# A macaron block (gated FFN, Taylor attention, gated FFN) with its five engine orders rewritten, its gate product padded to 128 rows and its bias product first

## What was changed

The lists of all five engines' tasks are written in another order (SyncE's stays). In TensorE's step, tasks with 32-column tiles stand next to each other (`values, sums, values, gate_hidden, sums`), `gate_scores` stands among other tasks, and the lags of the layers differ: the attention's later tasks run one sequence later, the layer OUT one to two sequences later than before. `th`, the weights of the gate product, gets 128 rows instead of 64, of which VectorE clears the lower 64 once, and the product runs over all 128 rows. `moments`, `rstd` and `shift` get one copy for each sequence instead of three. `path_biases` and `bias_rows` move to the start. The lists of ScalarE, VectorE and GpSimd follow TensorE's; of these the diff below shows GpSimd's step alone, and of the tail nothing.

```diff
--- before.py
+++ after.py
-        moments = per_layer("moments", 3, [P, NT, 2])
-        rstd = per_layer("rstd", 3, [P, NT])
-        shift = per_layer("shift", 3, [P, NT])
+        moments = per_layer("moments", NSEQ, [P, NT, 2])
+        rstd = per_layer("rstd", NSEQ, [P, NT])
+        shift = per_layer("shift", NSEQ, [P, NT])
-        th = per_layer("th", 2, [NT * DM, P])
+        th = per_layer("th", 2, [P, P])
...
             def gate_scores(n, f):
                 await_drained(pe, "th", f, n)
                 g_, done = fill(pe, "sc", f, n)
-                rows = slice(0, DM * NT)
-                pe.matmul(g_[:, 0:PATHS * NT], th[f][n % 2][:, :], wo2[rows, :], start=True, stop=True)\
-                    .then_inc(done, 1)
+                if f == IN and n == 0:
+                    pe.wait_ge(padding_ready, 1)
+                pe.matmul(g_[:, 0:PATHS * NT], th[f][n % 2][:, :], wo2, start=True, stop=True).then_inc(done, 1)
...
             def front():
+                path_biases()
                 transpose_in(0, IN)
                 transpose_in(1, IN)
-                path_biases()
                 gate_hidden(0, IN)
                 gate_scores(0, IN)
                 path_hidden(0, IN, 0)
+                path_hidden(0, IN, 1)
                 gate_hidden(1, IN)
-                path_hidden(0, IN, 1)
                 transpose_hidden(0, IN, 0)
                 transpose_hidden(0, IN, 1)
                 gate_scores(1, IN)
@@ -411,101 +412,129 @@
                 path_hidden(1, IN, 1)
                 gate_hidden(2, IN)
                 transpose_hidden(1, IN, 0)
+                gate_scores(2, IN)
                 transpose_hidden(1, IN, 1)
-                gate_scores(2, IN)
                 path_hidden(2, IN, 0)
+                transpose_in(3, IN)
                 path_out(1, IN)
-                transpose_in(3, IN)
                 path_hidden(2, IN, 1)
+                gate_hidden(3, IN)
+                transpose_hidden(2, IN, 0)
 
             def step(k):
-                only(gate_scores, k - 4, OUT)
+                only(gate_scores, k + 3, IN)
+                only(project_v, k - 1, 1)
+                only(project, k - 1, 0)
+                only(sums, k - 2, 0)
+                only(values, k - 2, 0)
+                only(transpose_hidden, k - 6, OUT, 0)
+                only(transpose_hidden, k + 2, IN, 1)
+                only(project_v, k - 1, 2)
+                only(project, k - 1, 1)
+                only(spread_den, k - 3, 0)
+                only(transpose_hidden, k - 6, OUT, 1)
+                only(path_hidden, k + 3, IN, 0)
+                only(scores, k - 2, 3)
+                only(transpose_in, k + 4, IN)
+                only(values, k - 2, 1)
+                only(sums, k - 2, 1)
+                only(values, k - 2, 2)
+                only(gate_hidden, k - 5, OUT)
+                only(sums, k - 2, 2)
+                only(scores, k - 1, 0)
+                only(spread_den, k - 3, 1)
+                only(path_hidden, k + 3, IN, 1)
+                only(path_out, k - 6, OUT)
+                only(path_out, k + 2, IN)
+                only(gate_scores, k - 5, OUT)
+                only(values, k - 2, 3)
+                only(gate_hidden, k + 4, IN)
+                only(sums, k - 2, 3)
+                only(scores, k - 1, 1)
                 only(transpose_seq, k)
-                only(sums, k - 2, 3)
-                only(transpose_hidden, k + 2, IN, 0)
-                only(scores, k - 1, 1)
-                only(gate_hidden, k + 3, IN)
-                only(path_hidden, k - 4, OUT, 0)
-                only(project_v, k - 1, 2)
-                only(project, k, 0)
-                only(path_hidden, k - 4, OUT, 1)
+                only(transpose_in, k - 4, OUT)
+                only(path_hidden, k - 5, OUT, 0)
+                only(project_out, k - 3)
                 only(project_v, k - 1, 3)
-                only(transpose_hidden, k - 4, OUT, 0)
-                only(values, k - 2, 3)
-                only(transpose_hidden, k - 4, OUT, 1)
+                only(path_hidden, k - 5, OUT, 1)
+                only(transpose_hidden, k + 3, IN, 0)
+                only(project_v, k, 0)
                 only(scores, k - 1, 2)
-                only(transpose_hidden, k + 2, IN, 1)
-                only(sums, k - 1, 0)
-                only(spread_den, k - 2, 0)
-                only(project_v, k, 0)
-                only(values, k - 1, 0)
-                only(gate_scores, k + 3, IN)
-                only(project, k, 1)
-                only(path_out, k - 4, OUT)
-                only(scores, k - 1, 3)
-                only(path_out, k + 2, IN)
-                only(path_hidden, k + 3, IN, 0)
-                only(values, k - 1, 1)
-                only(spread_den, k - 2, 1)
-                only(transpose_in, k - 3, OUT)
-                only(sums, k - 1, 1)
-                only(transpose_in, k + 4, IN)
-                only(scores, k, 0)
-                only(project_out, k - 2)
-                only(gate_hidden, k - 3, OUT)
-                only(path_hidden, k + 3, IN, 1)
-                only(sums, k - 1, 2)
-                only(values, k - 1, 2)
-                only(project_v, k, 1)
 
...
             def step(k):
+                only(sum_keys, k - 2, 2)
+                only(input_scaling, k + 5, IN)
+                only(residual, k - 6, OUT)
+                only(input_scaling, k - 4, OUT)
+                only(output_scaling, k + 1, IN)
+                only(sum_keys, k - 2, 3)
+                only(residual, k + 1, IN)
+                only(sum_keys, k - 1, 0)
+                only(output_scaling, k - 6, OUT)
+                only(cut_inverse, k - 2)
                 only(sum_keys, k - 1, 1)
-                only(sum_keys, k - 1, 2)
                 only(seq_scaling, k + 1)
-                only(output_scaling, k - 4, OUT)
-                only(sum_keys, k - 1, 3)
-                only(residual, k + 2, IN)
-                only(output_scaling, k + 2, IN)
-                only(residual, k - 2, OUT)
-                only(input_scaling, k + 5, IN)
-                only(sum_keys, k, 0)
-                only(input_scaling, k - 2, OUT)
-                only(cut_inverse, k - 1)
 
...
             def tanh(n, f):
                 g_, done = take(act, "th", f, n)
                 rows = slice(0, DM * NT)
-                act.activation(th[f][n % 2][:, :], g_[rows, 0:P], ACT.Tanh, bias=bo1[rows, 0:1]).then_inc(done, 1)
+                act.activation(th[f][n % 2][rows, :], g_[rows, 0:P], ACT.Tanh, bias=bo1[rows, 0:1]).then_inc(done, 1)
...
+            for layer in th:
+                for tile in layer:
+                    ins = dve.memset(tile[NT * DM:, :], 0.0)
+            ins.then_inc(padding_ready, 1)
...
             def front():
                 norm_in_statistics(0, IN)
+                bias_rows()
                 norm_in_statistics(1, IN)
                 norm_in_statistics(2, IN)
+                norm_in_statistics(3, IN)
                 side_taps(0, IN)
-                bias_rows()
-                norm_in_statistics(3, IN)
                 side_taps(1, IN)
                 choose_path(0, IN)
                 mask_hidden(0, IN, 0)
...
```

More of the change, by code:

```diff
@@ L137, in macaron @@
         eps_ready = sem("eps_ready")
+        padding_ready = sem("padding_ready")
         cut_ready = sem("cut_ready")
@@ L458, in step @@
-                only(values, k - 1, 2)
-                only(project_v, k, 1)
-            def tail():
-                gate_scores(4, OUT)
-                path_hidden(4, OUT, 0)
+            def tail():
+                transpose_hidden(2, OUT, 0)
+                sums(6, 0)
+                gate_hidden(3, OUT)
+                values(6, 0)
+                project(7, 0)
+                spread_den(5, 0)
+                scores(6, 3)
+                project(7, 1)
+                gate_scores(3, OUT)
+                values(6, 1)
+                sums(6, 1)
+                scores(7, 0)
+                sums(6, 2)
+                values(6, 2)
+                project_v(7, 1)
+                path_hidden(3, OUT, 0)
+                spread_den(5, 1)
@@ L464, in tail @@
                 sums(6, 3)
                 project_v(7, 2)
+                transpose_in(4, OUT)
                 scores(7, 1)
-                transpose_hidden(4, OUT, 0)
-                path_hidden(4, OUT, 1)
+                project_v(7, 3)
+                transpose_hidden(2, OUT, 1)
+                project_out(5)
+                path_out(2, OUT)
+                transpose_hidden(3, OUT, 0)
                 values(6, 3)
+                gate_hidden(4, OUT)
+                scores(7, 2)
@@ L470, in tail @@
                 sums(7, 0)
-                project_v(7, 3)
-                scores(7, 2)
+                path_hidden(3, OUT, 1)
                 spread_den(6, 0)
                 values(7, 0)
+                gate_scores(4, OUT)
+                transpose_hidden(3, OUT, 1)
```

(274 more changed lines are left out.)

## What the kernel has to compute

```python
x = x + 0.5 * ffn(layernorm(x))     # layer IN
x = x + attention(layernorm(x))
x = x + 0.5 * ffn(layernorm(x))     # layer OUT, same weights

def ffn(x):                          # 9 paths, DM = 32
    xm = k0 * x[s-1] + k1 * x[s] + k2 * x[s+1]
    h = einsum('sd,pdm->spm', xm, W1) + b1
    paths = einsum('spm,pmd->spd', h, W2) + b2
    scores = tanh(xm @ Wo1 + bo1) @ Wo2 + bo2
    best = paths[argmax(scores)]     # one path for each row
    return layernorm(x + best) * gamma + beta

def attention(x):                    # 16 heads, FEAT 16, HEAD_DIM 64, causal
    # the 2nd-order Taylor features give 1 + s + s*s/2 for each pair of rows
    num, den = masked(1 + s + s*s/2) @ v, its row sums
    return (num / (den + 1e-12)) @ Wo.T
```

## The kernel as it stood

| what | value |
|---|---|
| time, median of 3 (range) | 279.19 us (277.78 to 279.79) |
| profiled execution: its own time | 277.97 us |
| profiled execution: span of its trace | 276.2 us |
| TensorE (PE) busy | 251.2 us, 91% |
| TensorE weight loads (PEld) busy | 171.6 us, 62% |
| VectorE (DVE) busy | 177.2 us, 64% |
| ScalarE (ACT) busy | 164.8 us, 60% |
| GpSimd (POOL) busy | 133.2 us, 48% |
| chain of waits that ended last | PE 75%, POOL 9%, DVE 9%, issue 3%, ACT 2% |
| PE busy in 40 slices, tenths | 0598879999999999999999999999999998999782 |
| granted TensorE clock in 40 slices, tenths | 9999999999999999999999999999999999999978 |

### Its profile

The page is one execution under the profiler, slowest core; times in us unless marked ns, Lnnn a source line. Parts: engine busy times, 40 slices in busy tenths (PEclk is TensorE's granted clock), DMA queues, the critical chain, the costliest instruction groups (busy, mean ns, idle before and its releaser), DMA issues.

```text
span 276.2 us, 6944 instructions
## 1 busy us (share of the span) xinstructions
PE 251.2 (91%) x2710; PEld 171.6 (62%) x2710; DVE 177.2 (64%) x465; ACT 164.8 (60%) x314; POOL 133.2 (48%) x247
## 2 busy tenths in 40 slices
PE   0598879999999999999999999999999998999782
PEld 0266644756676577566766678667666854867671
DVE  2359656774767386567777559666664764787574
ACT  2333759777864985486628764878387647542310
POOL 4612677359245944173345455456374339451412
PEclk9999999999999999999999999999999999999978
DMA  7600000000000000000000000000000000000001
GB/s 240 216 0 1 4 1 0 2 2 2 0 4 2 0 2 2 0 2 1 2 21 1 4 2 19 2 2 0 21 2 1 2 21 0 4 2 0 21 19 38
DMA packets 5023, 4.63 MB, mean 17 GB/s; under 512 B 256, under 2 KB 4480, under 8 KB 4992
## 3 DMA queue, kind: packets, MB, share of 16 engines
q1 hardware_dynamic: 4416, 2.62, 3.2%
q10 hardware_dynamic: 576, 1.57, 1.5%
HBM read 3.14 MB, written 1.05 MB: 15 GB/s over the span
## 4 chain that ended last, share of the span: by engine, by line
PE 75%; POOL 9%; DVE 9%; issue 3%; ACT 2%; DMA 1%; POOLq 0%; DVEq 0%
PE G L356 15%; PE G L392 11%; PE G L326 9%; PE S L339 8%; PE G L293 6%; PE Dn L370 6%; PE G L275 5%; PE G L317 5%; PE G L282 4%; PE G L380 2%; POOL shift L568 2%; POOL rstd L563 2%; PE G L269 1%; PE G L252 1%; PE G L261 1%
## 5 line engine op out<-in xcount | busy, mean ns | idle before, releaser
L625 POOL TENSOR_TENSOR A<-A 128x512 f32<-128x512 f32 x32 | 41.1, 1287 | 72.2 <-ACT A L751 52.7
L742 ACT ACTIVATE A<-S 128x768 f32<-128x768 f32 x64 | 48.1, 806 | 5.3 <-PE S L339 5.3
L356 PE MATMUL G<-A,V 128*32 128x256 f32 (+1 forms) x1024 | 48.6, 328 | 0.1
L973 DVE SCALAR_TENSOR_TENSOR A<-A,causal 128x1024 f32<-128x1024 f32 x32 | 39.8, 1243 | 7.9 <-ACT A L742 7.6
L356 PEld LDWEIGHTS G<-A,V 128*32 128x32 f32 x1024 | 30.1, 110 | 22.4 <-issue 9.5
L985 DVE TENSOR_TENSOR yT<-num,G 128x1024 f32<-128x1024 f32 x16 | 19.5, 1220 | 29.1 <-PE G L380 29.1
L691 ACT ACTIVATE num<-G 128x512 f32<-128x512 f32 x32 | 19.1, 595 | 31.4 <-PE G L356 31.4
L326 PE MATMUL G<-wvT,xaT 128*128 128x512 f32 x64 | 34.0, 614 | 0.0
L392 PE MATMUL G<-woT,yT 128*128 128x128 f32 x256 | 30.6, 278 | 0.0
L339 PE MATMUL S<-qs,ks 32*128 32x128 f32 (+1 forms) x512 | 29.9, 347 | 0.6 <-ACT A L742 0.6
L392 PEld LDWEIGHTS G<-woT,yT 128*128 128x128 f32 x256 | 29.2, 192 | 0.8
(11 more groups left out here) (84 smaller groups left out, 375.6 us busy)
## 6 DMA issues: line engine op xcount, KB each, us to landing
out_dram<-x_out SPq DMA_DIRECT2D x8, 128.0 KB, 1.8
x_in<-in_x_dram SPq DMA_DIRECT2D x1, 640.0 KB, 9.3
second<-in_second_dram ACTq DMA_DIRECT2D x1, 589.5 KB, 4.7
woT<-in_wo_dram SPq DMA_DIRECT2D x1, 512.0 KB, 9.9
wvT<-in_wv_dram ACTq DMA_DIRECT2D x1, 512.0 KB, 8.6
x_in<-in_x_dram SPq DMA_DIRECT2D x1, 256.0 KB, 4.9
wqk<-in_wqk_dram ACTq DMA_DIRECT2D x1, 256.0 KB, 7.5
first<-in_first_dram ACTq DMA_DIRECT2D x1, 176.5 KB, 3.0
```

Source lines behind the costliest of these rows:

```text
L356: mm = pe.matmul(g_[HALF * j:HALF * (j + 1), L * e + P * key:L * (e + 1)], V[n % NX][:, key, col:col + HALF], a[:, 1:3, j, :] if key == 0 ...
L625: pool.tensor_tensor(a[:, 3, :, :], a[:, 2, :, :], a[:, 0, :, :], ALU.add).then_inc(sum_ready, 1)
L742: act.activation(a[:, 0:3, pair_, :].rearrange("p b h q -> p h b q"), S[:, pair_, 0:3 * P].rearrange("p h (b q) -> p h b q", q=P), ACT.Squ ...
L973: dve.scalar_tensor_tensor(v, v, 1.0, wide, ALU.add, ALU.mult).then_inc(masked, 1)
```

## Timing with the edit

Change in run time: -4.9%.

| | before | after |
|---|---|---|
| time, median (range) | 279.26 us (277.78 to 279.79, 4 runs) | 265.35 us (264.44 to 266.27, 4 runs) |
| ratio to before | | 0.9509, 95% interval 0.9463 to 0.9554 |
| span of the trace | 276.2 us | 264.5 us |
| TensorE busy | 251.2 us | 241.7 us |
| TensorE idle (span less busy) | 25.0 us | 22.8 us |

The account below looks back on a forecast made before the run. The prediction took TensorE's list as the bound in the steps: 279.2 us, less 15 for fewer changes of tile and the gate product, plus 3.5 of idling at the start, about 267.5 us, 8 times in 10 between 259.5 and 275.5.

Parts of the forecast that it names:

- The mechanism: In the steps TensorE never stops, so the time its list needs counts; fewer changes of tile shorten it.
- the 0.13 us that the prediction read from the sums: Price of one change of tile on TensorE: eight sums take 0.58 us before a full tile, 0.45 before values.
- the 0.1 that it took: Price in us for one change of tile on TensorE, taken as the mean of entering and leaving.
- about 120 would go: Changes of tile removed from TensorE's list over the program, at 0.1 us each: 12 us gained.
- 28 to 12: Changes of tile in one TensorE step: about 28 in the old order, 12 in the new.
- 3 us of its own: Gain from 16 gate products of 18 columns on TensorE, run as full tiles among full tiles.
- 0.12 us between full tiles: Estimated time the gate product holds TensorE as a full tile among full tiles, against 0.32 us before.
- The 15 us forecast for TensorE: Gain in TensorE's list: 12 us from fewer changes of tile and 3 us from the gate product.
- 3.5 us more idling: Loss on TensorE at the start, where attention comes later and step 0 faces longer chains through VectorE and GpSimd.
- The tail: End of the program: same chain of the last sequence, more independent work ahead of it, no gain expected.
- The way to be slower that the prediction named: Each step waits 2.5 us for evictions or the S banks, so the gain is gone; slower had chance 0.08.
- The 283 us given for that way: Where the kernel ends if each step waits 2.5 us for evictions or S banks, with the slower start.

## Looking back

### Why the prediction was right, and where three of its terms were wrong

With 265.35 us the time lay in the range (259.5 to 275.5), 2 us under the forecast of 267.5 (its sum, 279.2 - 15 + 3.5, is 267.7). The mechanism was named rightly. That the time came so near was in part luck: too much gain from TensorE's list and a loss at the start that did not come cancelled each other.

- **The main cause was named rightly.** TensorE was the limit, and a change of the array's tile form (full, 32 columns, 32 or 64 rows) from one task to the next costs it about 0.1 us. The rewritten order has 117 such changes instead of 204; the lists of ScalarE, VectorE and GpSimd were rewritten with it, SyncE's was not. When 45 of them were brought back (two of the four groups of sums put between full tiles, the gate product on 64 rows again) with every other list and lag left as in the change, the time rose by 4.6 us, from 265.35 to 269.97 us: 0.103 us for one. The padding alone in the old orders took away 25 changes and 2.65 us, 0.106 us for one. Both figures are means over the whole program. In the stretch between the first and the last output projection (`project_out`), where TensorE hardly waits, both of these runs give 0.13 us for one (24 changes more, 152.77 to 155.93 us; 14 fewer, 172.91 to 171.12 us). So the 0.13 us that the prediction read from the sums was nearer there than the 0.1 that it took. By an estimate that gives all 87 changes the same price, 0.103 to 0.13 us each, they make 9.0 to 11.3 us of the 13.9; TensorE's busy time fell by 9.5 us. The Trainium skill, TensorEngine Tiling (Array Packing), section Key Properties, says that changing the tiling mode, and not just the tile, drains TensorE. The traces agree that a change costs time: eight sums hold TensorE for 0.57 to 0.58 us when a full tile follows and for 0.43 to 0.45 us when values of the same form follow. The neighbours pay too: with the sums moved between full tiles, the full group ahead of them held TensorE for 0.31 us instead of 0.22.
- **The number of changes was overestimated.** The prediction said that about 120 would go; 87 did. It took the saving of a full turn (28 to 12) eight times, which is 128, and only 8 off for turns that lack a layer and for the tail. By a count of the list, the turns go from 162 to 76 changes, but the front only from 11 to 8, and the tail, which is longer now (77 tasks instead of 51), from 31 to 33.
- **The gate product was counted twice.** The prediction gave it 3 us of its own beside its share of the changes. Alone in the old orders the padding took 2.65 us, and its 25 changes at 0.103 us, the price from the run with 45 changes brought back, make 2.6; next to nothing is left over for the product itself. The estimate for the product, 0.12 us between full tiles, named no row; 0.14 us was measured there. The 15 us forecast for TensorE were too much, against 9.5 us less busy time in the two traces.
- **The start moved the other way.** The prediction put 3.5 us more idling into the start, as attention begins later there. TensorE's idle time in the first 60 us fell from 15.5 to 12.5 us, and to 13.4 us in the changed kernel with the bias product in its old place, whose time of 264.9 us shows no difference. The waits of TensorE in that stretch, after:

```profile
PE Dn L301 <- DMA second<-in_second_dram: 5.6, 1, 5.6
PE G L253 <- ACT xn L741: 2.9, 2, 2.7
PE G L262 <- DVE xm L964: 1.6, 2, 1.4
PE S L340 <- ACT ks L817: 0.7, 1, 0.7
PE G L271 <- DVE hm L991: 0.6, 1, 0.6
PE G L271 <- ACT th L765: 0.5, 1, 0.5
PE G L276 <- ACT hT L729: 0.4, 1, 0.4
```

  The columns are engine, tile and line, what was waited for, total us, times, longest. Gone is a wait of 2.8 us (two times 1.4) of the transposes of the attention's input for ScalarE's normalised rows, and one of 0.6 us of the first sums for GpSimd. What was taken for a cost, the later start of attention, may be what hid these chains, as the work of the first layer for other sequences now stands ahead of them. This is argued from the lists and not shown: no run changed the lag alone.
- **The tail gave nothing, as forecast** (8.5 us idle before, 8.7 after), and the new order brought no wait for banks into the steps: 1.6 us of idle time from 60 to 240 us, 1.0 before. The way to be slower that the prediction named, waits for banks in each turn, was real all the same: with the sums of the last two groups moved 1.2 us later in the turn, ScalarE stood still for 2.27 us in a turn, TensorE waited 5.4 us in six turns, in five of them for ScalarE to empty a bank, and the time rose to 275.48 us. The 283 us given for that way set the loss equal to the gain; eight turns of 2.5 us are 20 us, which by the prediction's own terms ends near 288.
- **What stays open.** TensorE's busy time (9.5 us less) and its idle time (2.2 us less) make up the 11.7 us by which the two traced executions differ. The medians differ by 13.9 us, as the traced execution of before was 1.3 us faster than its median and that of after 0.9 us slower. Half-rate stretches at the start, told below, are part of this: in the changed kernel with the bias product in its old place, the trace has a shorter one and 239.1 us busy instead of 241.7. The 45 changes brought back are about half of the 87. With them the kernel was still 8.8 us faster than the kernel before beside it (269.97 against 278.8 us). The other 42 changes at 0.103 to 0.13 us would make 4.3 to 5.5 of that, and 2.1 us less idle time of TensorE another part; the last 1.2 to 2.4 us were not located. The lags, the other engines' orders and the added copies of the normalisation's numbers were not run by themselves.

### What to carry to other kernels

Where TensorE never waits, look at the start-to-start distance of one and the same group before different neighbours: the difference is a first price for a change of tile, and the count of changes in the list times that price is an estimate of what an order can give. Put narrow groups of one form together, and try padding a product of few columns to the form of its neighbours (with 18 columns it gained 2.65 us here). But check who consumes the group that is moved: with sums delayed by 1.2 us TensorE idled 6.3 us more here, where 23 changes of tile were worth about 2.5. Count the changes over the front and the tail too, not one turn times the number of turns.

### What the runs showed of the hardware that was not expected

Padding the gate product from 64 to 128 rows, in the old orders, made it cheaper between full tiles: it held TensorE for 0.14 us instead of 0.33.

In every trace the groups near the start ran at about half rate, until about 18 us in some traces and about 24 us in others. The profile does not show it there: the granted clock of these stretches stands at 1.00. After the change:

```profile
18.73 0.67 PE L253 MATMUL G<-ident,xn 128*128 128x128 f32 x2
19.27 2.90 PE L294 MATMUL G<-second,hT 99*128 99x128 f32 x12
...
26.51 1.50 PE L294 MATMUL G<-second,hT 99*128 99x128 f32 x12
```

The same twelve products take 2.90 us and later 1.50 us, nearly the ratio of the two levels of the clock, 1.2 and 2.4 GHz. A later stretch does show it: with the padding alone in the old orders, the granted clock from 30 to 32 us was 0.50, after a wait of 1.41 us before 28.73, and four products took 1.72 us there against 0.95 later. In the trace of the change TensorE had waited 2.73 us before 10.65 and 1.40 us before 12.74. With the bias product in its old place the twelve at 19.40 us took 1.57 us, and that execution's busy time was 239.1 us instead of 241.7. The stretch's end differs between traces of kernels that run the same list up to there (the twelve took 2.90 us with the sums of groups 2 and 3 moved, 1.57 us with all four moved), so it is not put down to the bias product's place.
